# Attention kernel: the output weights' split cut in five pieces over groups 0 and 1, and the split of group 2's input moved

**Trace summary.** How to read it: one execution, slowest core, us unless ns; L and a number is a source line. 1 busy time by engine, 2 the same in 40 slices (tenths; PEclk the granted TensorE clock), 3 DMA queues, 4 the chain that set the end, 5 groups by cost and what they waited for, 6 DMA issues and landing times.

```text
span 741.2 us, 18053 instructions
## 1 busy us (share of the span) xinstructions
PE 710.1 (96%) x5700; PEld 577.9 (78%) x5700; DVE 471.1 (64%) x1185; ACT 331.3 (45%) x859; POOL 302.3 (41%) x325
## 2 busy tenths in 40 slices
PE   5899989999999999999999999999999999999867
PEld 5787557788878888787888788887878888886657
DVE  4626456666675857576676767575766767676653
ACT  1424633544453544536354635445363546355311
POOL 7223432534353443525353524435253534245511
PEclk9999959999999999999999999999999999999899
DMA  9994222216161716335161716163351616171102
GB/s 353 408 171 149 70 75 72 69 44 152 35 164 36 177 38 134 81 95 121 45 151 38 165 38 174 43 134 80 89 125 38 148 33 172 38 172 43 51 31 85
DMA packets 75142, 80.31 MB, mean 108 GB/s; under 512 B 11352, under 2 KB 74072, under 8 KB 74208
## 3 DMA queue, kind: packets, MB, share of 16 engines
q1 hardware_dynamic: 75104, 79.82, 41.0%
HBM read 36.07 MB, written 10.49 MB: 63 GB/s over the span
## 4 chain that ended last, share of the span: by engine, by line
PE 88%; DVE 5%; DMA 3%; issue 2%; ACT 1%; SPq 1%; POOL 0%; DVEq 0%; ACTq 0%; POOLq 0%
PE bank L437 20%; PE bank L439 18%; PE bank L438 18%; PE bank L549 6%; PE bank L577 5%; PE bank L567 5%; PE bank L516 4%; PE bank L517 3%; PE bank L518 3%; DMA w_tmp<-Wk_ip_dram 3%; PE bank L608 2%; PE bank L652 1%; DVE prod L1449 1%; PE bank L535 1%; PE bank L481 1%
## 5 line engine op out<-in xcount | busy, mean ns | idle before, releaser
L1920 POOL TENSOR_TENSOR e_lo<-expT,e_hi 73x512 fp32r<-73x512 f32 x160 | 205.7, 1289 | 342.6 <-ACT e_hi L970 342.6
L1449 DVE TENSOR_TENSOR prod<-bank,expT 78x512 f32<-78x512 f32 x160 | 109.1, 682 | 66.1 <-PE bank L439 52.2
L1026 ACT ACTIVATE expT<-bank 73x512 f32<-73x512 f32 x160 | 94.1, 588 | 105.6 <-PE bank L549 105.6
L437 PE MATMUL bank<-att_hi,wo_lo 128*128 128x256 f32 x400 | 116.8, 292 | 4.1 <-DVE y L1558 3.1
L437 PE MATMUL bank<-x_hi,wq_lo 128*128 128x256 f32 x400 | 113.8, 285 | 2.8 <-DVE x_lo L1370 2.0
L438 PE MATMUL bank<-att_lo,wo_hi 128*128 128x256 f32 x400 | 113.3, 283 | 0.0
L439 PE MATMUL bank<-att_hi,wo_hi 128*128 128x256 f32 x400 | 113.2, 283 | 0.0
L439 PE MATMUL bank<-x_hi,wq_hi 128*128 128x256 f32 x400 | 113.1, 283 | 0.0
L438 PE MATMUL bank<-x_lo,wq_hi 128*128 128x256 f32 x400 | 113.0, 283 | 0.0
L970 ACT ACTIVATE e_hi<-expT 73x512 fp32r<-73x512 f32 x160 | 100.5, 628 | 23.6 <-PE bank L439 23.4
L1437 DVE TENSOR_REDUCE rowmax<-bank 128x4 f32<-128x292 f32 x160 | 73.1, 458 | 36.5 <-PE bank L518 34.7
(11 more groups left out here) (141 smaller groups left out, 1335.8 us busy)
## 6 DMA issues: line engine op xcount, KB each, us to landing
stack<-q_hi SPq DMA_DIRECT2D x160, 128.0 KB, 3.7
x_in<-xT_dram SPq DMA_DIRECT2D x17, 640.0 KB, 5.5
stack<-q_lo SPq DMA_DIRECT2D x80, 128.0 KB, 3.7
y<-xT_dram SPq DMA_DIRECT2D x80, 128.0 KB, 4.2
yT_dram<-y SPq DMA_DIRECT2D x80, 128.0 KB, 1.7
w_tmp<-Wk_dram SPq DMA_DIRECT2D x2, 1280.0 KB, 9.3
w_tmp<-Wk_ip_dram SPq DMA_DIRECT2D x1, 2560.0 KB, 19.8
w_v<-Wv_dram SPq DMA_DIRECT2D x1, 2560.0 KB, 25.4
```

The costliest lines, as they stand in the source:

```text
L437: nc.tensor.matmul(out, w_lo, v_hi, start=start, stop=False)
L1026: act.activation(expT[0:T, p % RING, :, :], st_ps[0:T, :].rearrange("p (a s) -> p a s", a=2), ACT.Exp, scale=SCALE).then_inc(s["exp_done"], 1)
L1449: dve.tensor_tensor(prod[:, p % 2, :, :], gram_ps[0:UROWS, :].rearrange("p (a s) -> p a s", a=2), expT[0:UROWS, p % RING, :, :], ALU.mult) ...
L1920: pool.tensor_tensor(e_lo[:, p % LBUF, :, :], expT[0:T, p % RING, :, :], e_hi[:, p % EBUF, :, :].bitcast(F32), ALU.subtract).then_inc(s["e ...
```

**Starting point.**

| what | value |
|---|---|
| median of 3 runs | 739.79 us (739.68 to 743.97) |
| the profiled execution's own time | 743.1 us |
| its span | 741.2 us |
| TensorE busy | 710.1 us, 96% |
| VectorE busy | 471.1 us, 64% |
| ScalarE busy | 331.3 us, 45% |
| GpSimd busy | 302.3 us, 41% |
| mean granted TensorE clock | 0.982 |

**Task.**

```python
q = heads(hidden_states @ W_q)
...
probs_t = softmax(scores_t, axis=-1)
text_out = einsum('bhst,bhtd->bhsd', probs_t, v_t)
...
fused = attn_scores + 0.5 * sem          # sem: cosine of the text mix with each image token
probs_ip = softmax(fused, axis=-1) * spatial_mask[None, None, :, None]
ip_out = einsum('bhsn,bhnd->bhsd', probs_ip, v_ip)
out = (text_out + ip_out) @ W_out + b_out + residual
```

**Change tried.** ScalarE split the five slices `k` of the output weights in one instruction and now does so in five. Slices 4, 0, 1 and 2 stand at four places in group 0's list, slice 3 at its end. VectorE subtracted the whole in one instruction at the end of group 0's list. Now slices 4 and 0 stand at two places in it, and slices 1, 2 and 3 in group 1's. The split of group 2's input (`next_input`) moves up in group 0, on ScalarE ahead of `high(n, 8)`, on VectorE ahead of `maxima(n, 4, 1)` and `product(n, 8)`. SyncE's wait for `wolo_done` of 1 now ends with slice 4, which is the one on `y`.

```diff
--- before.py
+++ after.py
@@ -1106,10 +1106,10 @@
             def ones():
                 act.wait_ge(s["ones_done"], 1)
 
-            def split_wo():
+            def split_wo(k):
                 act.wait_ge(s["wo_loaded"], 16)
                 act.wait_ge(s["vblk_done"], 2 * B)
-                rounded(flat(wo_hi[:, :, :]), flat(wo_tmp[:, :, :])).then_inc(s["wohi_done"], 1)
+                rounded(wo_hi[:, k, :], wo_tmp[:, k, :]).then_inc(s["wohi_done"], 1)
 
             def exps(n, p):
                 if n.b is not None:
@@ -1163,8 +1163,8 @@
                 if n.tb is not None:
                     att_split(n.g - 1, c)
 
-            def output_weights(n):
-                split_wo()
+            def output_weights(n, k):
+                split_wo(k)
 
             def body(n):
                 exps(n, 0)
@@ -1277,25 +1277,29 @@
                 high(n, 4)
                 exps(n, 6)
                 high(n, 5)
-                output_weights(n)
+                output_weights(n, 4)
                 score(n, 2, 0)
+                output_weights(n, 0)
                 high(n, 6)
                 values(n, 2)
                 exps(n, 7)
                 score(n, 2, 1)
+                output_weights(n, 1)
                 high(n, 7)
                 queries(n, 4)
+                output_weights(n, 2)
                 score(n, 3, 0)
                 exps(n, 8)
                 score(n, 3, 1)
+                next_input(n)
                 high(n, 8)
                 values(n, 3)
                 moved(n, 1)
                 score(n, 4, 0)
                 exps(n, 9)
                 high(n, 9)
-                next_input(n)
                 score(n, 4, 1)
+                output_weights(n, 3)
                 maxima(n)
 
             def last(n, o, q):
@@ -1588,9 +1592,10 @@
                 slink(dve.tensor_copy(ipv_hi[b][:, n0:n1], whole))
                 lo_part(ipv_lo[b][:, n0:n1], whole, ipv_hi[b][:, n0:n1]).then_inc(s["vblk_done"], 1)
 
-            def wo_rest():
-                dve.wait_ge(s["wohi_done"], 1)
-                lo_part(flat(wo_lo[:, :, :]), flat(wo_tmp[:, :, :]), flat(wo_hi[:, :, :])).then_inc(s["wolo_done"], 1)
+            def wo_rest(k):
+
+                dve.wait_ge(s["wohi_done"], (k + 1) % KC + 1)
+                lo_part(wo_lo[:, k, :], wo_tmp[:, k, :], wo_hi[:, k, :]).then_inc(s["wolo_done"], 1)
 
             def product(n, p):
                 if n.b is not None:
@@ -1654,8 +1659,12 @@
                 if n.tb is not None and c < 2:
                     finish(n.g - 1, c, n.b is None)
 
-            def output_weights(n):
-                wo_rest()
+            def output_weights(n, k):
+                wo_rest(k)
+
+            def late_output_weights(n, k):
+                if n.tb is not None and not n.two:
+                    wo_rest(k)
 
             def body(n):
                 queries(n, 0)
@@ -1663,6 +1672,7 @@
                 product_before(n, PAIRS - 1)
                 product(n, 0)
                 output(n, 2)
+                late_output_weights(n, 1)
                 norm(n)
                 queries(n, 1)
                 maxima(n, 0, 1)
@@ -1673,6 +1683,7 @@
                 queries(n, 2)
                 product(n, 2)
                 output(n, 3)
+                late_output_weights(n, 2)
                 maxima(n, 1, 1)
                 logit(n)
                 product(n, 3)
@@ -1680,6 +1691,7 @@
                 maxima(n, 2, 0)
                 weight_low(n)
                 output(n, 4)
+                late_output_weights(n, 3)
                 queries(n, 3)
                 scale_text(n, 0)
                 add_image(n, 0)
```

**Outcome.** Change in run time: +0.98%.

| kernel | median us | range, runs | ratio to the kernel before, 95% interval |
|---|---|---|---|
| before | 739.73 | 737.14 to 743.97, 4 | 1 |
| changed | 746.94 | 745.08 to 748.60, 4 | 1.0098 [1.0058, 1.0139] |

The change made the kernel about 1% slower, 7.2 us by the medians. Runs of one and the same kernel differ by several us: in 19 later runs the kernel before took 735.91 to 743.86 us at mean granted clocks of 0.997 down to 0.977, and the changed kernel's four runs lie between 0.977 and 0.984. The profiled execution of before (743.1 us) is among its slowest, so the two traces show only 3.0 us of the 7.2.

The account below looks back on a forecast made before the run. The prediction took TensorE, busy 96%, to bound the kernel over the whole span, but to wait at the seam between groups 0 and 1. It summed 739.8 - 1 - 8.2 + 4.8 to about 736 us, range 731.5 to 741.5.

Parts of the forecast that it names:

- Step 1: Seam between groups 0 and 1: TensorE idles 2.05 us for VectorE's input split; moving it up leaves about 1 us less idle.
- Step 2: From the seam on: some 16.5 us at half clock cost about 8.2 us; likeliest, the clock holds and this is regained.
- Step 3: Group 1: VectorE's three slices expose the chain through maxima and weights; 3 to 4.5 us of the 8.2 return as waits.
- the strongest way to end slower: Seam and group 1: slices delay evictions, the gap stays, group 1's waits bring a second half-clock stretch; about 746 us.
- Step 4: Slice durations: five on ScalarE take 3.65 us instead of 2.86; VectorE's three in group 1 about 0.7 us each.

**Why the prediction was wrong.**

**The main cause.** The prediction said 736 us (731.5 to 741.5) and gave slower by over 1% a chance of 0.06; the kernel took 746.94 us against 739.73, 0.98% more. That is just inside 1%, but 5.4 us above the range. The cost lies in the slices, above all in those on VectorE in group 1. With VectorE's slices alone, and nothing else changed, the kernel took 743.61 us against 739.19 of the kernel before, 4.4 us more. Slice 2 stands in front of a maxima reduction and the logits; ScalarE's eviction of a score bank stands behind the logits; TensorE waits 1.7 us for it, where it waited 0.5 us, and then the granted clock goes to half, in the changed kernel from about 123 to 129.8 us. All four profiled kernels with these slices in group 1 and that wait left as it is show the wait and the fall behind it. With 12 unused matmuls put into the wait, which shorten nothing, the fall is gone in all three kernels that have them; for the changed kernel that gave 744.43 us.

The traces price both parts. From the score product before the one that waits to the turn of the maxima at group 1's end, TensorE took 20.3 to 20.6 us in the three kernels without slices on VectorE there, 24.5 to 25.9 us in the four with them, and 22.4 us in the three with slices and extra matmuls. So the slices and the waits behind them cost about 2 us, and the fall of the clock 2 us or more. With ScalarE's split whole again as well as the extra matmuls the kernel took 740.96 us, 2.2 us above the kernel before run beside it (738.75). So by the medians 5.0 us of the 7.2 lie in these two: the fall that VectorE's slices bring, and ScalarE's slices.

**Step 1, failed: the seam, the passage from group 0 to group 1, was said to be bound by the input split on VectorE.** The prediction took the 2.05 us in which TensorE waits for `x_lo` as the gap, and expected 1 us less idle once the split was moved up: two pieces of 0.5 to 1 us, before the turn of the maxima and before group 1's first score product. With the split moved alone, TensorE waited 0.58 us before the turn of the maxima, as placed, but then 2.09 us ahead of group 1's first product with `stack`, together 2.67 us. That product needs the maxima's row, which is transferred into `stack`, and the moved subtraction stands in front of the last maxima reduction. The row's low part was done at 96.72 us instead of 97.12, and the product started at 99.71 instead of 100.16, 3.0 us behind the row in both. Before, the chain of the maxima ran beside the wait for the input and ended just as late; the half clock of the projection hid it. The gap had two ends, and the prediction priced the second too low. In the changed kernel, whose clock was already at half there, the wait ahead of `stack` was 0.84 us. By its time the moved split alone gave nothing, and by the medians lost 2.2 us: 741.36 us, ratio 1.0045 [1.0004, 1.0085].

**Step 2, failed: "the clock holds".** The prediction counted 8.2 us for the stretch at half clock and expected to get it back. In the changed kernel's trace the clock fell at 88.9 us, 7 us sooner, and again at 123 us; it was at half for about 20 us in these two stretches, where the kernel before had one of about 17. The four runs had mean clocks of 0.977 to 0.984. The trap was in the baseline as well: of 19 runs of the kernel before, eight had a mean clock of 0.992 or more and took 735.9 to 738.8 us. So in many of its runs there was no long stretch at half speed to win back, and the trace that the prediction was read from was one of its slowest. Nor was a fall worth 8.2 us. The eight runs of the kernel before with the high clocks have a median of 736.8 us, its other eleven one of 740.6: 3.8 us between them. In the traces it is much the same: with VectorE's slices alone, and so without the 3.49 us subtraction there, the clock was at half for about 3.4 us at the seam instead of 17, and the way from group 1's first product to the score product before the one that waits was 4.4 us shorter. Behind that product the same kernel lost 4.5 us.

**Step 3, half right: what group 1 gives back.** The prediction saw that VectorE's slices lie in an exposed chain and gave group 1 3 to 4.5 us of waits as an offset to the clock's gain (4.8 in its sum, without a reason for the difference). The place was right, and with the clock held the slices cost less, about 2 us. That such a wait can bring down the clock again stood only in the sentence on the strongest way to end slower, at 746 us, and in the main that is what came: the evictions were late, the wait moved instead of going away, and a second stretch at half clock followed.

**Step 4, right in size for ScalarE, low for VectorE, wrong in weight: the slices' own durations.** Five slices on ScalarE were estimated at 3.65 us and took 3.69 (737 ns each). VectorE's were put at 0.7 us and took 905 ns in the mean. The cost did not lie in the 0.8 us more of work on ScalarE, but in what stood behind a slice: an eviction that began at 87.16 us before began at 87.67 us, and TensorE's wait for it went from 0.76 to 1.42 us. By the medians ScalarE's slices cost 2.1 us with the rest as changed (744.87 us without them). With the extra matmuls in group 1 the kernel was 4.7 us above the kernel before run beside it (744.43 us), and 2.2 us above it without these slices (740.96), so they cost 2.5 us there. The intervals of the compared ratios overlap.

**What stays open.** What ScalarE's slices do is shown in part only. In all four traces with these slices and no extra matmuls in group 0 the clock fell at 88 to 89 us; with ten extra matmuls ahead of the product that waits there it held past 100 us. In four of the five traces with ScalarE's split whole it held to 96 us or later, but in the fifth it fell at 88 us too, behind the same waits. In the changed kernel's trace the early fall left no lag at 123 us, where it was 1.09 us ahead. The profiled pair differs by 3.0 us, the medians by 7.2. That the rest comes from how often the clock falls is likely from the mean clocks of the runs, but no trace of a run of the kernel before without the fall was taken. The 0.9 us that the thirteen looped groups add, whose code is the same, go with ScalarE's slices: these groups took 531.9 to 532.2 us in the five traces with them and 531.2 to 531.4 in the five without. Why is not known. The five longer runs, 743.3 to 747.3 us, of the kernel with the moved split alone have no trace either.

**What to carry to other kernels.**

A large instruction cut into pieces still costs what stands behind each piece: before a piece is put into a list, follow the next instruction behind it to the engine that bounds the kernel, here slice, maxima, logits, eviction, score product. Before a wait is moved away, look for the second chain that ends at the same place. And when a gain is to come from the granted clock, look at several runs of the baseline first: part of them may have it already.

**What the runs showed of the hardware that was not expected.**

The granted clock makes the time of identical work vary, far behind the place of a change too. With VectorE's slices moved to the end of group 0, three runs of four took 752.4 to 752.8 us and one 743.9; in the trace the last group, whose code had not changed, ran at half clock for over 20 us, and from the last looped turn of the maxima to the end it took 78.3 us (672.27 to 750.6) against 72.5 (671.68 to 744.2) in the changed kernel and 69.8 to 72.7 in the other eight traces. That the moved slices caused this is not shown. Ten runs of the kernel with extra matmuls in group 1 had mean clocks of 0.970 to 0.985 and took 742.0 to 750.5 us. The Trainium skill, "TensorE: Matmul & The Clock Gate", section "What's actually happening", says that the monitor behind the clock gate runs freely and does not start anew with a kernel, so that one kernel can differ from run to run; the spread of these ten runs agrees with that.

Useless work can pay: 12 matmuls whose result nobody reads, 1.56 us in a wait of 1.71 us, kept the clock at 1.00 where it had fallen to 0.50, and group 1 ended at 137.39 us instead of 139.51.

VectorE and GpSimd slowed one another in group 1. Two subtractions on GpSimd took 3.72 us beside VectorE's slice and logits, and 2.52 us at the same place in the kernel before; the logits' first step on VectorE took 1.15 us, and 0.68 us at that place before, against a median of 0.31 over the kernel. These 0.47 us and the 0.74 us that the slice takes ahead of the maxima make the 1.2 us by which TensorE's wait grew. The Trainium skill, "GPSIMD Engine Reference", section "8. Key points", says that the two engines share their paths to SBUF and contend when VectorE reads two SBUF inputs; the slice and the logits' step both do, and the trace agrees.
